# Weight steps carried by TensorE's product instead of ScalarE's bias, other shares for three engines, and rows for VectorE fetched in pairs

## The chip, the cores and the metric

The kernel runs on one core of a Trainium2 chip. The time is the device time of one execution in microseconds (us). Before the change it is 15,808.76 us, the median of three runs (15,803.55 to 15,808.91). In the prediction "can't be told from no change" means within 0.2%, some 32 us.

## The reference

One layer of a network over T = 8 x 2048 = 16,384 rows of D = 256 values: a graph layer (adjacency times the normalised rows, two dense layers of width 1024), and then a feed-forward layer whose costly part is a max-plus product:

```python
def blk_fn(xx):
    t = jnp.max(xx[:, None, :] + Wt[None, :, :], axis=-1) + bt      # T x 1024, a maximum over 256 terms
    z = t[:, :, None]
    cvx = jnp.max(z * sl_cvx[None] + of_cvx[None], axis=-1)
    ccv = jnp.min(z * sl_ccv[None] + of_ccv[None], axis=-1)
    return s * cvx + (1.0 - s) * ccv
trop = jax.lax.map(blk_fn, xb).reshape(T, FFN)
classical = jax.nn.gelu(xf @ Wc + bc, approximate=False)
g = jax.nn.sigmoid(xf @ Wg + bg)
out = (g * trop + (1.0 - g) * classical) @ Wd + bd
```

All of it is float32.

## The kernel before, in words

Five stages run one after the other: `stage_prepare`, `stage_gnn`, `stage_norm`, `stage_tropical`, `stage_ffn`. The change touches the first (slightly) and the fourth.

`stage_tropical` computes, for each of the 1024 features f and each of the 16,384 rows, the maximum over d of x[d] + w[f, d]. Features lie on the 128 partitions (8 tiles), rows lie along the free dimension. The rows are shared out among three engines that work at the same time:

- ScalarE has 6 blocks of A_WIDE = 970 rows. The maximum is a chain of ReLUs: with the differences of neighbouring d, m <- relu(m + (x[d] - x[d+1]) + (w[d] - w[d+1])). TensorE adds the difference of x to the chain in PSUM (`t_achain`, `a_pass`, line 980): its stationary operand `t_pick` selects one of 32 d, its moving operand `t_ax` holds the differences in three bf16 parts on 96 partitions. ScalarE (line 1027) then applies the ReLU in place, with the difference of w as its per-partition bias (`s.dw`).
- VectorE has 9 blocks of V_WIDE = 980 rows and takes two d in one instruction. TensorE's `v_pass` (line 995) adds differences of x and of w to the chain `t_vchain`; the differences of w come as three more rows of the stationary operand `t_vwt`, against rows of ones in `t_vx`. VectorE (line 1061) takes max(row + cut, chain), where the row of x is a full copy on all partitions (`t_row`, a ring of 8 rows that SyncE fills, line 843).
- GpSimd has the last GW = 16,384 - 6 x 970 - 9 x 980 = 1,744 rows and works without TensorE (lines 942 and 945).

A **pass** is the product for one chain and one step: two matmuls, of 512 columns and of the rest. Two chains g = 0, 1 (two feature tiles) alternate on each engine, so that while ScalarE or VectorE works on one, TensorE prepares the other. TensorE runs its passes in one fixed order, a **group** of seven: A A V A V A V, that is 4 passes for ScalarE and 3 for VectorE. There are 12,288 A passes and 9,216 V passes, so 3,072 groups. TensorE waits before an A pass for the ReLU on the same chain (`a_relued`), before a V pass for VectorE's maximum on the same chain (`v_maxed`).

SyncE issues nearly all transfers from one ordered program, clocked by `v_maxed`: for each unit of 16 d pairs it waits for and reloads 16 rows of the ring, one after the other, and then loads VectorE's weights for the next unit (`load_vwt`), a slice of `t_vx` and `t_ax`, and stores finished blocks.

Of the kernel before, what the change touches and what calls it, by code (L numbers as in the profile page):

```python
# [18 lines left out]
P = 128  # L19
F32 = mybir.dt.float32  # L20
BF16 = mybir.dt.bfloat16
# [11 lines left out]
A_WIDE, V_WIDE = 970, 980  # L33
# [19 lines left out]
class Shared:  # L53


    def __init__(self, nc, ctx, io):
# [20 lines left out]

        self.wp_d = dram("wp_scratch", [PARTS, 2, FT // 2 * (D // 2) + UNIT // 2, P], BF16)
# [12 lines left out]
    def hold_weights(self, ctx):  # L91

        self.wt = ctx.enter_context(self.nc.sbuf_tensor("wt", [P, self.FT, self.D + 1], F32))
        self.dw = ctx.enter_context(self.nc.sbuf_tensor("dw", [P, self.FT, self.D], F32))
        self.cut = ctx.enter_context(self.nc.sbuf_tensor("cut", [P, self.FT, self.D // 2], F32))
# [19 lines left out]
def stage_prepare(s):  # L115
# [3 lines left out]
    with ExitStack() as ctx:  # L119
# [7 lines left out]
        C3 = 1  # L127
        dwf = sb("p_dw", [P, FT, NQ])
# [10 lines left out]
        with nc.Block() as block:  # L139
            @block.sync  # L140
            def _(sp):
# [14 lines left out]
                for m in range(PARTS):  # L156
                    for g in range(2):
                        sp.dma_start(s.wp_d[m, g, 0:FT // 2 * NQ, :].rearrange("(n p) f -> p n f", p=NQ),
                                     part[:, m, 0].rearrange("p (n g f) -> p n g f", g=2, f=P)[:, :, g])\
                            .then_inc(ws_out, 16)  # L160
                        sp.dma_start(s.wp_d[m, g, FT // 2 * NQ:], part[0:UNIT // 2, m, 0, g * P:(g + 1) * P])\
                            .then_inc(ws_out, 16)
                sp.wait_ge(ws_out, 16 * PARTS * 2 * 2)
# [25 lines left out]
            def _(dve):  # L189
# [6 lines left out]
                dve.tensor_tensor(s.dw[:], s.wt[:, :, 0:D], s.wt[:, :, 1:D + 1], ALU.subtract)\  # L196
                    .then_inc(w_done, 1)
                dve.tensor_tensor(dwf[:, :, 0:1], s.wt[:, :, 0:1], s.wt[:, :, 1:2], ALU.subtract)\
                    .then_inc(w_done, 1)
                dve.tensor_tensor(dwf[:, :, 1:NQ - 1], s.wt[:, :, 1:D - 4:2], s.wt[:, :, 3:D - 2:2],  # L200
                                  ALU.subtract).then_inc(w_done, 1)
                dve.tensor_copy(dwf[:, :, NQ - 1:NQ], s.wt[:, :, D - 3:D - 2]).then_inc(w_done, 1)
# [544 lines left out]
def stage_tropical(s):  # L747
# [25 lines left out]
    UQ = UNIT // 2  # L773
    XR = 8
# [4 lines left out]
    with ExitStack() as ctx:  # L779
# [8 lines left out]
        pick = sb("t_pick", [SEL, UNIT, P], BF16)  # L788
# [13 lines left out]
        vwt_in = [sem("t_vwt_in0"), sem("t_vwt_in1")]  # L802
        row_in = [sem(f"t_row_in{r}") for r in range(XR)]
# [14 lines left out]
        with nc.Block() as block:  # L818
            @block.sync
            def _(sp):  # L820
# [10 lines left out]

                def load_vwt(n):
# [703 lines left out]
```

## Time and profile before

| what | value |
|---|---|
| time, median of 3 | 15,808.76 us |
| profiled execution: time, span | 15,809.44 us, 15,807.2 us |
| mean granted clock of TensorE | 0.98 |
| busy: TensorE matmul, VectorE, ScalarE, GpSimd | 89%, 89%, 92%, 76% of the span |
| memory traffic | 3,201 MB, mean 203 GB/s |
| `stage_tropical` | from about 1,413 us to about 13,366 us |

Busy shares are means over stages with different limits, so they don't say what the change is worth. The stage that the change touches fills three quarters of the span, and its engines are read there, in the steady part. TensorE's matmuls overlap each other, and their ends are modelled, so its busy time isn't its load; starts are read instead.

### The profile page before, as it was taken

The numbers are of one execution on the slowest core, as the hardware profiler recorded it, in microseconds if no ns is written. First come the engines' busy times: TensorE is split into PE (matmuls) and PEld (weight loads), VectorE is DVE, ScalarE is ACT, GpSimd is POOL, SyncE is SP. The second block draws the span as 40 slices with busy tenths as digits, with TensorE's granted clock in tenths as the row PEclk, the third lists the DMA queues.
The fourth block names the chain that finished last, engine by engine and source line by source line (L and its number), as shares of the span: only waits on it lengthen the run. The fifth ranks groups of instructions, "written<-read, shape, count | busy, mean of one in ns | idle before, by whom it ended". The sixth has DMA issues, their size and how long they took to land. (4 is left out here: it accounts for less than half of the span.)

```text
span 15807.2 us, 245409 instructions
## 1 busy us (share of the span) xinstructions
PE 14121.4 (89%) x53324; PEld 5039.8 (32%) x53324; DVE 14142.2 (89%) x12929; ACT 14604.6 (92%) x15112; POOL 11960.8 (76%) x4678
## 2 busy tenths in 40 slices
PE   8996999999989899899999999999999998898998
PEld 5663222222222222222222222222222222444444
DVE  7776999999999999999999999999999998999998
ACT  3446999999999999999999999999999999999998
POOL 2325999999999999999999999999999980000000
PEclk9997999999999999999999999999999999999999
DMA  1118777777777777777777777777777775111111
GB/s 54 46 43 301 241 250 248 251 245 244 250 247 252 242 246 251 247 247 257 248 247 244 249 250 247 247 246 249 249 248 244 247 245 187 47 48 52 47 50 43
DMA packets 1013209, 3201.02 MB, mean 203 GB/s; under 512 B 126871, under 2 KB 300631, under 8 KB 1012253
## 3 DMA queue, kind: packets, MB, share of 16 engines
q1 hardware_dynamic: 941564, 2725.82, 51.9%
q0 software_dynamic: 70784, 464.34, 7.7%
q8 instruction: 466, 7.63, 0.2%
q14 instruction: 395, 3.23, 0.1%
HBM read 3027.52 MB, written 162.19 MB: 202 GB/s over the span
## 5 line engine op out<-in xcount | busy, mean ns | idle before, releaser
L1027 ACT ACTIVATE t_achain<-t_achain,dw 128x970 f32<-128x970 f32 x12240 | 11780.1, 1061 | 133.8 <-PE t_achain L980 109.4
L1061 DVE SCALAR_TENSOR_TENSOR t_vchain<-t_row,cut,t_vchain 128x980 f32<-128x980 f32 x9144 | 10780.0, 1239 | 1071.3 <-PE t_vchain L995 1048.2
L980 PE MATMUL t_achain<-t_ax,t_pick 96*128 96x512 bf16 (+1 forms) x24576 | 7191.3, 374 | 1141.0 <-ACT t_achain L1027 1063.2
L942 POOL TENSOR_TENSOR t_grun<-t_grun,t_grow 128x1744 f32<-128x1744 f32 x2040 | 7887.9, 3867 | 6.7
L995 PE MATMUL t_vchain<-t_vx,t_vwt 128*128 128x512 bf16 (+1 forms) x18432 | 5385.2, 373 | 52.1 <-DMA t_vwt<-wp_scratch 15.5
L945 POOL TENSOR_SCALAR t_grun<-t_grun,wt 128x1744 f32<-128x1744 f32 x2040 | 3476.7, 1704 | 0.1
L980 PEld LDWEIGHTS t_achain<-t_ax,t_pick 96*128 96x128 bf16 x24576 | 1506.9, 97 | 6143.2 <-ACT t_achain L1027 6028.7
L995 PEld LDWEIGHTS t_vchain<-t_vx,t_vwt 128*128 128x128 bf16 x18432 | 1568.0, 98 | 2746.3 <-DVE t_vchain L1061 1370.3
L1248 PE MATMUL f_chain<-f_t,f_diag 128*128 128x512 f32 x1536 | 804.1, 649 | 246.2 <-ACT f_chain L1363 211.6
L1350 ACT ACTIVATE f_piece<-f_t,f_rel,coef 128x1024 f32<-128x1024 f32 x768 | 919.6, 1230 | 0.9 <-DVE f_ccv L1456 0.2
L340 POOL TENSOR_TENSOR g_sqa<-g_sq 128x512 f32<-128x512 f32 x32 | 40.6, 1268 | 671.4 <-ACT g_sq L470 671.4
L1344 ACT ACTIVATE f_piece<-f_t,f_dif 128x1024 f32<-128x1024 f32 x384 | 461.0, 1232 | 83.2 <-DVE f_cvx L1478 83.2
L1248 PEld LDWEIGHTS f_chain<-f_t,f_diag 128*128 128x128 f32 x1536 | 299.7, 203 | 646.8 <-ACT f_chain L1363 246.6
L389 PE MATMUL g_ps_h<-g_agg,g_w 128*128 128x512 f32 x1024 | 450.6, 598 | 58.2 <-ACT g_agg L453 58.2
L1231 PE MATMUL f_ps_h<-f_xT,f_wg 128*128 128x512 f32 x1024 | 484.2, 606 | 0.0
L1231 PE MATMUL f_ps_h<-f_xT,f_wc 128*128 128x512 f32 x1024 | 474.1, 596 | 0.0
L1266 PE MATMUL f_ps_o<-f_wd,f_cl 128*128 128x256 f32 x2048 | 473.9, 380 | 0.0
L409 PE MATMUL g_ps_y<-g_w,g_h 128*128 128x256 f32 x2048 | 459.5, 380 | 4.6 <-ACT g_h L481 4.6
L1266 PEld LDWEIGHTS f_ps_o<-f_wd,f_cl 128*128 128x128 f32 x2048 | 390.1, 190 | 79.0 <-issue 28.7
L409 PEld LDWEIGHTS g_ps_y<-g_w,g_h 128*128 128x128 f32 x2048 | 388.2, 191 | 70.6 <-issue 20.2
L470 ACT ACTIVATE g_sq<-g_h 128x512 f32<-128x512 f32 x256 | 161.4, 631 | 263.8 <-DVE g_h L565 216.0
L481 ACT ACTIVATE g_h<-g_h,rw 128x512 f32<-128x512 f32 x256 | 163.4, 711 | 234.0 <-DVE g_h L587 234.0
(128 smaller groups left out, 6694.4 us busy)
## 6 DMA issues: line engine op xcount, KB each, us to landing
t_row<-dx_scratch SPq DMA_DIRECT2D x4608, 490.0 KB, 4.6
t_grow<-dx_scratch POOLq DMA_DIRECT2D x256, 1744.0 KB, 10.3
f_t<-t_scratch SPq DMA_DIRECT2D x128, 512.0 KB, 3.5
t_vx<-dxs_scratch SPq DMA_DIRECT2D x885, 61.2 KB, 2.5
t_scratch<-t_vout SPq DMA_DIRECT2D x74, 490.0 KB, 4.0
t_ax<-dxs_scratch SPq DMA_DIRECT2D x597, 60.6 KB, 2.1
dxs_scratch<-n_part SPq DMA_DIRECT2D x96, 256.0 KB, 3.8
t_scratch<-t_aout SPq DMA_DIRECT2D x50, 485.0 KB, 5.4
```

The lines of the kernel that those rows point to most:

```text
L409: mm = pe.matmul(ps_y[:, t], h[:, par, f, t * P:(t + 1) * P], w2[:, f], start=(f == 0), stop=(f == FT - 1))
L942: pool.tensor_tensor(grun[:, f], old, src, ALU.add).then_inc(g_moved, 1)
L945: pool.tensor_scalar(grun[:, g], grun[:, g], BIG, s.wt[:, half * GF + g, e + 1:e + 2], ALU.min, ALU.max)\
L980: mm = pe.matmul(achain[g][:, lo:hi], pick[:, j, :], ax[0:SEL, u, lo:hi], start=(u == 0 and j == 0), stop=True, skip_group_check=True)
L995: mm = pe.matmul(vchain[g][:, lo:hi], vwt[g][:, n % 2, q, :], vx[:, u, lo:hi], start=(u == 0 and q == 0), stop=True, skip_group_check=True)
L1027: act.activation(achain[g][:, 0:AW], achain[g][:, 0:AW], ACT.Relu, bias=step)\
L1061: ins = dve.scalar_tensor_tensor(chain, row[:, r], cut, chain, ALU.max, ALU.max)
L1231: mm = pe.matmul(ps_h[:, slot, b * BANK:(b + 1) * BANK], w[:, c, f * P:(f + 1) * P], xT[:, par, c, b * BANK:(b + 1) * BANK], start=(c == 0 ...
L1248: mm = pe.matmul(chain[:, b * BANK:(b + 1) * BANK], diag[:, f, m], t[:, f % TR, b * BANK:(b + 1) * BANK], start=False, stop=True, skip_gro ...
L1266: mm = pe.matmul(ps_o[:, q % 2, k % OT], cl[:, par, f, k * P:(k + 1) * P], wd[:, f], start=False, stop=(f == FT - 1))
L1344: act.activation(piece[:, k % AR], ti, ACT.Relu, bias=dif[:, 2 * side + 1, f, p:p + 1], scale=dif[:, 2 * side, f, p:p + 1]).then_inc(piece ...
L1350: act.activation(piece[:, k % AR], ti, ACT.Identity, bias=rel[:, side, f, p:p + 1], scale=s.coef[:, 2 * side, f, p:p + 1]).then_inc(piece_ ...
```

## The change

**The weight steps.** ScalarE's ReLU loses its bias. The difference of w becomes three more rows (96 to 98) of the stationary operand, now `t_awt` (one for each of the two chains, 32 steps each) in place of the shared `t_pick`; `t_ax` gets rows of ones there, and the product contracts over all 128 partitions in place of 96. `stage_prepare` now splits 384 instead of 128 differences of w into bf16 parts (through TensorE, ScalarE and VectorE) and writes them to memory; SyncE loads 16 steps of `t_awt` at a time, four times for two A units. GpSimd clears and sets the rows of ones of `t_ax` too before TensorE may start.

**The shares.** A_WIDE 970 to 976, V_WIDE 980 to 992, so GpSimd's share falls from 1,744 to 1,600 rows. The numbers of passes stay.

**The rows.** SyncE fetches two rows of the ring in one transfer, once both have been used, in place of one row once it has been used; VectorE waits for a pair.

```diff
-A_WIDE, V_WIDE = 970, 980
+A_WIDE, V_WIDE = 976, 992
...
-        C3 = 1
-        dwf = sb("p_dw", [P, FT, NQ])
+        C3 = DH + 1
+        dwf = sb("p_dw", [P, FT, D + NQ])
...
                 for m in range(PARTS):
                     for g in range(2):
+                        for c in range(DH):
+                            sp.dma_start(s.ws_d[m, g, 0:FT // 2 * D, :].rearrange("(n p) f -> p n f", p=D)
+                                         [c * P:(c + 1) * P], part[:, m, c].rearrange("p (n g f) -> p n g f", g=2, f=P)
+                                         [:, :, g]).then_inc(ws_out, 16)
+                        sp.dma_start(s.ws_d[m, g, FT // 2 * D:], part[0:UNIT, m, 0, g * P:(g + 1) * P]).then_inc(ws_out, 16)
...
-        pick = sb("t_pick", [SEL, UNIT, P], BF16)
+        awt = [sb(f"t_awt{g}", [P, UNIT, P], BF16) for g in range(2)]
...
+                def load_awt(n, half):
+
+                    at = (n // NU % (FT // 2)) * D + n % NU * UNIT + half * HA
+                    for g in range(2):
+                        sp.dma_start(awt[g][SEL:ROWS, half * HA:(half + 1) * HA, :], s.ws_d[:, g, at:at + HA, :])\
+                            .then_inc(awt_in[half], 16)
...
-                    with sp.Fori(0, UQ // XR) as i:
-                        m = sp.snap(n + i * (2 * XR))
-                        for r in range(XR):
-                            sp.wait_ge(v_maxed, m + (2 * r + 2))
-                            sp.dma_start(row[:, r], s.dx_d[ds(i * (2 * XR) + (2 * (q + r) + 1), 1), ds(v_begin(b), VW)]
-                                         .rearrange("a t -> (a t)").partition_broadcast(P)).then_inc(row_in[r], 16)
+                    at = sp.snap(v_begin(b))
+                    for r in range(0, XR, 2):
+                        sp.wait_ge(v_maxed, n + (2 * r + 4))
+                        sp.dma_start(row[:, r:r + 2], s.dx_d[2 * (q + r) + 1:2 * (q + r) + 4:2, ds(at, VW)]
+                                     .partition_broadcast(P)).then_inc(row_in[r // 2], 16)
...
+                    rows(b, n, u * UQ + half * XR)
+                    if half == 0:
+                        load_vwt(Q * NU + u + 1)
+                        if kk == 0:
+                            load_awt(R * NU + au, 1)
+                        elif kk == 1:
+                            load_awt(R * NU + au + 1, 0)
...
                     elif kk == 1:
+                        load_awt(R * NU + au + 1, 1)
                         load_ax(a1, au)
...
+                    elif kk == 2:
+                        load_awt(R * NU + au + 2, 0)
...
-                pool.memset(vx[SEL:P], 0.0).then_inc(pad_done, 1)
-                pool.wait_ge(pad_done, 1)
-                pool.memset(vx[SEL:ROWS], 1.0).then_inc(pad_done, 1)
-                pool.wait_ge(pad_done, 2)
+                for n, x in enumerate((vx, ax)):
+                    pool.memset(x[SEL:P], 0.0).then_inc(pad_done, 1)
+                    pool.wait_ge(pad_done, 2 * n + 1)
+                    pool.memset(x[SEL:ROWS], 1.0).then_inc(pad_done, 1)
+                    pool.wait_ge(pad_done, 2 * n + 2)
...
+                        if j % HA == 0 and g == 0:
+                            pe.wait_ge(awt_in[j // HA], aw + n * 32)
                         pe.wait_ge(a_relued, na + (p + 1))
...
-                            mm = pe.matmul(achain[g][:, lo:hi], pick[:, j, :], ax[0:SEL, u, lo:hi],
+                            mm = pe.matmul(achain[g][:, lo:hi], awt[g][:, j, :], ax[:, u, lo:hi],
...
-                                act.activation(achain[g][:, 0:AW], achain[g][:, 0:AW], ACT.Relu, bias=step)\
-                                    .then_inc(a_relued, 1)
+                                act.activation(achain[g][:, 0:AW], achain[g][:, 0:AW], ACT.Relu).then_inc(a_relued, 1)
...
-                        dve.wait_ge(row_in[r], seen)
+                        if r % 2 == 0:
+                            dve.wait_ge(row_in[r // 2], seen)
```

ScalarE, the head of the chain's loop, before. `dw` is the table of weight steps; the ISA row computes the address of its column and carries the wait.

```order
L1027 ISA [waits t_a_summed]
L1027 ACTIVATE t_achain<-t_achain,dw 128x970
L1021 REGISTER_ALU
L1027 ISA [waits t_a_summed]
L1027 ACTIVATE t_achain<-t_achain,dw 128x970
```

The same place after:

```order
L1053 ACTIVATE t_achain<-t_achain 128x976 [waits t_a_summed]
L1048 REGISTER_ALU
L1053 ACTIVATE t_achain<-t_achain 128x976 [waits t_a_summed]
L1048 REGISTER_ALU
L1053 ACTIVATE t_achain<-t_achain 128x976 [waits t_a_summed]
```

The ReLU has one operand less, and the wait has moved from the address row to the ReLU itself.

SyncE, the second unit of a round, the end of its rows and what follows, before. `t_row` is VectorE's ring, `t_vwt` its weights, `t_vx` its differences.

```order
L842 REGISTER_ALU
L843 ISA [waits t_v_maxed]
L843 DMA t_row<-dx_scratch 128x980
L839 REGISTER_ALU
L839 COMPARE_AND_BRANCH
L835 DMA t_vwt<-wp_scratch 3x2048 x2
L828 ISA
L828 DMA t_vx<-dxs_scratch 32x980
```

The same place after, the first half of that unit. `t_awt` is ScalarE's new weight operand.

```order
L854 REGISTER_ALU
L855 ISA [waits t_v_maxed]
L855 DMA t_row<-dx_scratch 128x2x992
L848 DMA t_vwt<-wp_scratch 3x2048 x2
L842 DMA t_awt<-ws_scratch 3x2048 x2
L834 ISA
L834 DMA t_vx<-dxs_scratch 32x992
```

The weights of the next unit now follow the first 8 of the 16 rows instead of all 16, behind them stand the two transfers for ScalarE's weights, and four row transfers of two rows take the place of eight of one.

## Rows read from the trace of the kernel before

**Rows 1.** Groups of instructions, 2,000 to 12,000 us: busy, mean of one, idle before.
```profile
L1027 ACT ACTIVATE t_achain<-t_achain,dw 128x970 f32<-128x970 f32 x10267 | 9881.1, 1061 | 80.8 <-PE t_achain L980 61.3 <-issue 19.0
...
L1061 DVE SCALAR_TENSOR_TENSOR t_vchain<-t_row,cut,t_vchain 128x980 f32<-128x980 f32 x7671 | 9043.5, 1239 | 882.1 <-PE t_vchain L995 881.4
```
**Rows 2.** Waits, 2,000 to 12,000 us: total, times, longest.
```profile
DVE t_vchain L1061 <- PE t_vchain L995: 881.4, 2589, 7.5
ACT t_achain L1027 <- PE t_achain L980: 61.3, 53, 6.8
```
**Rows 3.** Busy time by stretch: PE, PEld, DVE, ACT, POOL, granted clock, DMA.
```profile
13000.00:13100.00 100.00, 90.73 (x364) 25.69 (x364) 91.85 (x79) 100.00 (x105) 0.00 (x0) 1.00 0.63 214
```
**Rows 4.** Timeline at 13,350 us: start, length, engine, work, idle before.
```profile
13350.13 0.59 PE L980 MATMUL t_achain<-t_ax,t_pick 96*128 96x512 bf16 x2 [0.35 <-ACT t_achain L1027]
13350.55 0.58 PE L995 MATMUL t_vchain<-t_vx,t_vwt 128*128 128x512 bf16 x2
...
13351.28 3.54 DVE L1061 SCALAR_TENSOR_TENSOR t_vchain<-t_row,cut,t_vchain 128x980 f32<-128x980 f32 x3 [0.27 <-PE t_vchain L995]
...
13353.97 0.58 PE L980 MATMUL t_achain<-t_ax,t_pick 96*128 96x512 bf16 x2 [0.38 <-ACT t_achain L1027]
```
**Rows 5.** Timeline at 6,008 us: a ReLU that starts after its product.
```profile
6007.31 0.58 PE L980 MATMUL t_achain<-t_ax,t_pick 96*128 96x512 bf16 x2
...
6008.07 1.04 ACT L1027 ACTIVATE t_achain<-t_achain,dw 128x970 f32<-128x970 f32 x1
...
6009.18 0.58 PE L980 MATMUL t_achain<-t_ax,t_pick 96*128 96x512 bf16 x2
```
**Rows 6.** Timeline at 6,002 us: VectorE back to back, and the product after.
```profile
6001.66 1.25 DVE L1061 SCALAR_TENSOR_TENSOR t_vchain<-t_row,cut,t_vchain 128x980 f32<-128x980 f32 x1 [0.23 <-PE t_vchain L995]
...
6002.81 1.24 DVE L1061 SCALAR_TENSOR_TENSOR t_vchain<-t_row,cut,t_vchain 128x980 f32<-128x980 f32 x1
...
6002.96 0.59 PE L995 MATMUL t_vchain<-t_vx,t_vwt 128*128 128x512 bf16 x2
```
**Rows 7.** Timeline of ScalarE, stage_norm: no bias, PSUM source.
```profile
1219.47 1.02 ACT L705 ACTIVATE n_xT<-n_ps 128x1024 f32<-128x1024 f32 x1 [0.97 <-DMA dxs_scratch<-n_part]
1220.39 1.02 ACT L707 ACTIVATE n_dxT<-n_ps 128x1024 f32<-128x1024 f32 x1
```
**Rows 8.** Groups of ScalarE with PSUM source, whole span.
```profile
L1310 ACT ACTIVATE f_cl<-f_ps_h,bc 128x1024 f32<-128x1024 f32 x128 | 141.4, 1105 | 4.1 <-PE f_ps_h L1231 3.3
...
L707 ACT ACTIVATE n_dxT<-n_ps 128x1024 f32<-128x1024 f32 x32 | 32.6, 1019 | 1.4 <-PE n_ps L690 1.3
...
L446 ACT ACTIVATE g_adjT<-g_ps_t 128x256 f32<-128x256 f32 x64 | 20.7, 371 | 2.9 <-DVE g_adjT L525 2.9
```
**Rows 9.** Timeline of stage_prepare.
```profile
13.13 1.97 PE L174 MATMUL p_psw<-ident,p_dw 128*128 128x128 f32 x8 [13.13 <-DVE p_dw L202]
...
15.13 1.02 ACT L180 ACTIVATE p_part<-p_psw 128x1024 bf16<-128x1024 f32 x1 [13.11 <-PE p_psw L174]
...
16.19 1.23 DVE L207 TENSOR_TENSOR p_rest<-p_psw,p_part 128x1024 f32<-128x1024 f32 x1 [1.92 <-ACT p_part L180]
...
25.27 0.50 SPq L161 DMA_DIRECT2D wp_scratch<-p_part  x1
```
**Rows 10.** Timeline of the start of stage_tropical.
```profile
1419.74 6.63 POOL L911 MEMSET t_vx<- 3x7840 bf16 x1
...
1426.81 1.79 PE L980 MATMUL t_achain<-t_ax,t_pick 96*128 96x512 bf16 x4 [26.60 <-POOL t_vx L911]
...
1444.14 0.99 PE L995 MATMUL t_vchain<-t_vx,t_vwt 128*128 128x512 bf16 x2 [15.54 <-DMA t_vwt<-wp_scratch]
```
**Rows 11.** Landing of the row transfers; transfers by line; memory traffic.
```profile
DMA to landing us min/median/max: 3.2/4.6/18.8
...
t_row<-dx_scratch SPq DMA_DIRECT2D x4608, 490.0 KB, 4.6
t_grow<-dx_scratch POOLq DMA_DIRECT2D x256, 1744.0 KB, 10.3
```

More of the change, by code:

```diff
@@ L773, in stage_tropical @@
     UQ = UNIT // 2
+    HA = UNIT // 2
     XR = 8
@@ L801, in stage_tropical @@
         vx_in = [sem("t_vx_in0"), sem("t_vx_in1"), sem("t_vx_in2")]
-        vwt_in = [sem("t_vwt_in0"), sem("t_vwt_in1")]
-        row_in = [sem(f"t_row_in{r}") for r in range(XR)]
+        awt_in, vwt_in = [sem("t_awt_in0"), sem("t_awt_in1")], [sem("t_vwt_in0"), sem("t_vwt_in1")]
+        row_in = [sem(f"t_row_in{r}") for r in range(XR // 2)]
         a_summed, a_relued, v_summed, v_maxed = sem("t_a_summed"), sem("t_a_relued"), sem("t_v_summed"), sem("t_v_maxed")
@@ L857, in store_a, with unit @@
                         sp.dma_start(s.t_d[f0:f0 + P, ds(a * AW + A_WIDE, AW)], aout[g][:]).then_inc(a_out[g], 16)
-                def unit(c, i, k):
+                def unit(c, i, k, half):
                     Q, u, blk, kk = 3 * i + k // NU, k % NU, k // 3, k % 3
@@ L892, in _ @@
                         for k in range(3 * NU):
-                            with sp.Fori(c, c + 1) as here:
-                                unit(here, i, k)
+                            for half in range(2):
+                                with sp.Fori(c, c + 1) as here:
+                                    unit(here, i, k, half)
                 store_a(NA - 1, 3, NA * 4 * PASSES)
@@ L898, in _ @@
                 for half in range(2):
+                    sp.wait_ge(awt_in[half], (NA * 4 * NU + 1 - half) * 32)
                     sp.wait_ge(vwt_in[half], (NV * 4 * (NU // 2) + 1 - half) * 32)
@@ L1013, in _, with unit @@
                 act.sem_inc(a_relued, 2)
-                def unit(r, pair, u):
+                def unit(r, u):
                     n = act.snap(r * PASSES + u * (2 * UNIT))
@@ L1019, in unit @@
                         for g in range(2):
-                            step = s.dw[:, ds(pair * 2 + g, 1), ds(u * UNIT + j, 1)].rearrange("p a b -> p (a b)")
                             act.wait_ge(a_summed, n + (2 * j + g + 1))
@@ L1023, in unit @@
                                 act.wait_ge(a_out[g], r * 16 + 16)
[L1024 to L1035 removed]
+                                act.activation(aout[g][:], achain[g][:, 0:AW], ACT.Identity).then_inc(a_relued, 1)
+                            else:
+                                act.activation(achain[g][:, 0:AW], achain[g][:, 0:AW], ACT.Relu).then_inc(a_relued, 1)
+                with act.Fori(0, NA * 4) as r:
+                    with act.Fori(0, NU - 1) as u:
+                        unit(r, u)
+                    unit(r, NU - 1)
             @block.vector
```

65 lines of the change are left out of this document (29 added, 36 removed).

## The prediction

> **What bounds the kernel now.** I read the groups of instructions over 10,000 us of steady work first. ScalarE's ReLU is busy for 9,881 of them and idle before it for 81; VectorE's maximum has 882 us idle before it, nearly all put down to the product it needs [rows 1]. The list of waits says the same from the other side: VectorE waited 2,589 times for TensorE, ScalarE 53 times [rows 2]. After GpSimd has finished, from 13,000 us on, ScalarE is busy for all of 100 us and VectorE for 92 [rows 3]; so GpSimd ends more than 300 us before the stage does, and giving it fewer rows (8% less) gains nothing in itself.
>
> The timeline then gives the pace. The first A pass of a group starts at 13,350.13, that of the next at 13,353.97: a group of 4 A and 3 V passes takes 3.84 us [rows 4], so one ReLU takes 0.96 us, and 3,072 groups take 11,796 us. VectorE starts two maxima 1.15 us apart when it isn't held up [rows 6]; three of them need 3.45 us of the 3.84. ScalarE's own pace is the bound, and VectorE waits because TensorE's fixed order lets it go no faster than ScalarE.
>
> **The change, part by part: the ReLU.** No ReLU without a bias stands in the trace, but ScalarE's copies out of PSUM do, without a bias, 1,024 columns: two of them start 0.92 us apart and last 1.02 us [rows 7]. The groups give the price of a bias operand (1,105 ns with, 1,019 ns without, both 128x1024 from PSUM) as 0.086 us, and of a column ((1,019 - 371) / 768) as 0.84 ns [rows 8]. So the new pace by the copies is 0.92 - 48 x 0.00084 = 0.88 us for 976 columns; from the ReLU itself, 0.96 + 0.005 (6 more columns) - 0.086 = 0.88 us. I take 0.88. The bounds: 0.965, if the operand was hidden behind the instruction before it, and 0.86, if writing to PSUM saves some more. The wait moves into the ReLU and an address row goes; I cost both at nothing, since ScalarE's busy intervals already touch.
>
> The Trainium skill, "ScalarE: Activation LUTs", section "What ACT_TABLE_LOAD costs", gives 186 ns + 0.833 ns a column without pointer operands, 93 ns more for each one, and an overlap of 93 ns between neighbours. On the operand the trace agrees (86 ns). On the level it doesn't quite: by the Trainium skill 970 columns with a bias would pace at 0.995 us, the trace has 0.96. By the Trainium skill the new ReLU would last 1.00 us and pace at 0.91, and the loop below would take 3.73 us; the measured rows are used instead.
>
> **What is late next.** With 0.88, ScalarE needs 3.52 us for a group. VectorE gets 12 more columns, at 1.2 ns at most (1.23 us for 1,024 columns [rows 9]) some 0.013 us: 1.163 us each, 3.49 us a group. If engines' own paces were all, 3.52 would be it. But each chain also has a loop through TensorE, and TensorE keeps its order. The links, from starts:
> - from the start of a pass to the start of its consumer: 0.76 us for A (6,007.31 to 6,008.07) [rows 5], 0.73 us for V (13,350.55 to 13,351.28) [rows 4]
> - the consumer's own time: the ReLU 1.04 us [rows 5], after the change 1.04 - 0.086 + 0.005 = 0.96; the maximum 1.25, then 1.26 us [rows 6]
> - from its end to the next pass on that chain: 0.07 us (6,009.11 to 6,009.18) [rows 5] and 0.05 us (6,002.91 to 6,002.96) [rows 6]
> - from one pass to the next behind it in TensorE's order: 0.42 us (13,350.13 to 13,350.55) [rows 4]
>
> From an A pass to the second A pass after it, on the same chain, that is 0.76 + 0.96 + 0.07 = 1.79 us, about twice 0.88: this alone gives 3.58 us a group. For V it is 0.73 + 1.26 + 0.05 = 2.04 us. The longest loop mixes the two, because a V pass that comes late stands in front of an A pass. Over two groups: V to the next V on its chain (2.04), the A pass behind it (0.42), through its ReLU and the following one to the A pass three further on (1.79 + 0.88), to the next A on that chain (1.79), and the V pass behind it (0.42). These steps advance exactly 14 places in the order. The sum is 7.34 us, 3.67 us a group. The same loop before was 2.02 + 0.42 + 1.87 + 0.96 + 1.87 + 0.42 = 7.56, 3.78 us a group, under the 3.84 of ScalarE itself, which agrees with its few waits. So the loop takes over as the bound, and about half of what the bias costs comes back: 3.84 - 3.67 = 0.17 us, times 3,072 = 522 us less. An error of 0.03 us in each of the three consumer latencies moves the loop by 0.09 in two groups, 138 us in all.
>
> The wider passes are inside this: 992 instead of 980 columns is 1% of a 0.42 us step. The product over 128 instead of 96 rows has the same number of columns, and A and V passes, which differ in just that, both take 0.58 us [rows 4].
>
> **The weight transfers.** 768 transfers of 12 KB more. SyncE issues each half at least 22 A passes (20 us) before TensorE needs it, and a row transfer 40 times as large lands in 4.6 us at the median [rows 11]. I cost them at nothing; if they were late, TensorE would wait in front of both engines.
>
> **The rows in pairs.** A pair is fetched when both rows are used, so it has the time of the other 6 rows, 12 maxima or 4 groups: 14.7 us, where a single row had 16 maxima, 20.5 us. A row of 490 KB lands in 4.6 us at the median, GpSimd's 1,744 KB in 10.3 [rows 11]. A pair of 992 KB then takes 5 to 9 us, and up to 6 us are spare. What stands behind a waiting row on SyncE (weights, slices of `t_vx` and `t_ax`) waits up to 1.2 us longer, with 20 us in hand. Cost and gain: nothing. But one row landed only 18.8 us after its issue [rows 11], so this cover is thinner than before.
>
> **Preparation.** 16 more transposes at 1.97 / 8 us are 3.9 us; twice 2,048 more columns on ScalarE at 0.84 ns are 3.5; twice as many on VectorE at 1.2 ns 4.9; 18 more transfers to issue at 0.5 us are 9. Nothing lies beside them, since the stage ends with those transfers [rows 9]: 21 us. At the start of the tropical stage, two more memsets at 6.63 us stand on GpSimd before TensorE may begin. But its first V pass waited for its weights until 1,444 anyway [rows 10], so of the 13.3 us I take 8. Together +29 us.
>
> **The sum** against the profiled execution's 15,809.4 us (0.7 above the median of the runs, so nothing is to be converted): -522 + 21 + 8 = -493, hence 15,316 us. The restarts at the ends of rounds (ScalarE's idle time of 81 us in 10,000 [rows 1]) stay as they are.
>
> **Rivals.**
> 1. The loop doesn't bind as hard as I think: the ends of products are modelled, and ScalarE may take a product up faster than 0.76 us when it is the one in need (that row comes from one late pass, and ScalarE was hardly held up by it). Then the engines' paces rule, 3.52 us: -983 + 29, 14,855 us; halfway, 3.60 us, 15,101. For it: VectorE's 0.73 is a real wait, and is smaller. Against it: 0.76 is a start to start, and leaves hardly any room. 13%.
> 2. Late pairs. If each of GpSimd's 256 transfers [rows 11] pushes one pair out so that VectorE stands for 1 us, that is +256: 15,572 us. For it, the thinner cover; against it, 5 us spare and 8% less for GpSimd to fetch. 11%.
> 3. The bias operand is hidden when ReLUs follow closely, since an instruction's start overlaps the end of the one before. Then the ReLU paces at 0.965 us, a group takes 3.86: +61 + 29, 15,899 us, slower. It decides if dropping the operand saves less than 0.015 us a ReLU. For it: no row has PSUM to PSUM without a bias. Against it: copies without a bias overlap their neighbour by the same 0.1 us (1.02 long, 0.92 apart [rows 7]), so the overlap isn't the operand's. 6%.
> 4. It does what it says but the two loops and the rest eat all of it, within 32 us of before: 2%.
>
> The forecast has 68%, with its own range 15,200 to 15,450. To hold 8 in 10 I reach into rivals 1 and 2: 15,110 to 15,580. Faster by over 0.2% (32 us, about what can be told apart): 0.92; within it 0.02; slower 0.06.
>
> **What would show it.** In the profile after: ReLUs that last 0.96 to 0.97 us; A passes of neighbouring groups 3.67 us apart; ScalarE now with idle time put down to TensorE, some 4% of the steady part, and VectorE with less than the 9% of before; no idle time of VectorE put down to `t_row` but at the start; the graph stage starting 21 us later. Wrong if ScalarE still has no idle time (then pace and operand were misjudged), or if both engines show none (rival 1).

## The result and the profile after

The changed kernel takes 15,076.25 us (median of 4 runs, 15,075.04 to 15,079.71), the kernel before 15,806.31 beside it: a ratio of 0.9539, 95% interval 0.9522 to 0.9555. The forecast was 15,316 us, with a range of 15,110 to 15,580; the measured time lies 34 us below the range. The profiled execution took 15,075.04 us with a span of 15,073.0, against 15,809.44 and 15,807.2 before; the mean granted clock is 0.98 in both.

The groups of instructions over the same 10,000 us of steady work, which answer to [rows 1] (busy, mean ns of one, idle before and its releasers):

```profile
L1053 ACT ACTIVATE t_achain<-t_achain 128x976 f32<-128x976 f32 x10944 | 9728.1, 989 | 236.8 <-PE t_achain L1008 92.6
L1086 DVE SCALAR_TENSOR_TENSOR t_vchain<-t_row,cut,t_vchain 128x992 f32<-128x992 f32 x8176 | 9620.5, 1251 | 305.1 <-PE t_vchain L1023 274.5
```

In the same time 10,944 ReLUs fit instead of 10,267. ScalarE now has gaps, 237 us of them, and VectorE's have shrunk from 882 to 305. The list of waits, as [rows 2]:

```profile
PE t_achain L1008 <- ACT t_achain L1053: 311.6, 1410, 0.4
DVE t_vchain L1086 <- PE t_vchain L1023: 274.5, 1115, 7.1
PE t_vchain L1023 <- DVE t_vchain L1086: 267.4, 1272, 0.5
ACT t_achain L1053 <- PE t_achain L1008: 92.6, 181, 6.3
```

No engine is the bound by itself: TensorE waits for both, and VectorE waits about once every two groups. After GpSimd has ended, VectorE and ScalarE are both busy for 98 of 100 us, where [rows 3] had 92 and 100 (busy us of PE, PEld, DVE, ACT, POOL, granted clock, DMA):

```profile
12300.00:12400.00 100.00, 92.11 (x381) 28.59 (x386) 97.55 (x84) 98.26 (x112) 0.00 (x0) 1.00 0.72 234
```

ScalarE's timeline (start, length, number merged in a row, idle before) shows the pace over a long stretch, and the end of a round of 128 groups:

```profile
2869.03 1.87 ACT L1051 ACTIVATE t_aout<-t_achain 128x976 f32<-128x976 f32 x2
2870.76 3.64 ACT L1053 ACTIVATE t_achain<-t_achain 128x976 f32<-128x976 f32 x4
2874.57 57.72 ACT L1053 ACTIVATE t_achain<-t_achain 128x976 f32<-128x976 f32 x64 [0.17 <-PE t_achain L1008]
...
3331.95 1.87 ACT L1051 ACTIVATE t_aout<-t_achain 128x976 f32<-128x976 f32 x2
```

From 2,874.57 to 3,331.95 there are 506 ReLUs: 0.9039 us each, 3.616 us a group. The same stretch of the kernel before:

```profile
2931.80 2.05 ACT L1024 ACTIVATE t_aout<-t_achain,dw 128x970 f32<-128x970 f32 x2
2935.71 3.92 ACT L1027 ACTIVATE t_achain<-t_achain,dw 128x970 f32<-128x970 f32 x4 [1.87 <-issue]
2940.23 487.06 ACT L1027 ACTIVATE t_achain<-t_achain,dw 128x970 f32<-128x970 f32 x506 [0.60 <-PE t_achain L980]
```

506 ReLUs here take 487.06 us; without the last one's own 1.04 us that is 505 steps of 0.9624, 3.850 us a group. (The 3.84 of [rows 4] is one gap, rounded.)

The steady part is (3.850 - 3.616) x 3,072 = 719 us shorter. From the start of VectorE's first maximum to the start of its last one the stage went from 11,919.0 us (1,446.09 to 13,365.1) to 11,184.0 (1,470.81 to 12,654.8), 735 less; the other 16 are the ends of rounds, where every second one had ScalarE stand for 1.9 us and slow passes after it, and now has no gap. Preparation is 19.85 us longer, the start of the stage 4.9, and what follows the start of the last maximum is 23.9 us shorter (2,442.1 to 2,418.2). Sum: -735.0 + 19.85 + 4.9 - 23.9 = -734.2, and the spans differ by 734.2.

**The loop that now sets the pace.** The timeline over one period of two groups, from starts; how many instructions a row merges depends on the stretch asked for:

```profile
12605.71 7.05 DVE L1086 SCALAR_TENSOR_TENSOR t_vchain<-t_row,cut,t_vchain 128x992 f32<-128x992 f32 x6 [0.18 <-PE t_vchain L1023]
...
12607.45 1.13 PE L1008 MATMUL t_achain<-t_ax,t_awt 128*128 128x512 bf16 x4
...
12608.07 0.97 ACT L1053 ACTIVATE t_achain<-t_achain 128x976 f32<-128x976 f32 x1
...
12610.67 1.87 ACT L1053 ACTIVATE t_achain<-t_achain 128x976 f32<-128x976 f32 x2
...
12611.72 0.58 PE L1008 MATMUL t_achain<-t_ax,t_awt 128*128 128x512 bf16 x2 [0.22 <-ACT t_achain L1053]
...
12612.14 0.58 PE L1023 MATMUL t_vchain<-t_vx,t_vwt 128*128 128x512 bf16 x2
...
12612.94 3.57 DVE L1086 SCALAR_TENSOR_TENSOR t_vchain<-t_row,cut,t_vchain 128x992 f32<-128x992 f32 x3 [0.18 <-PE t_vchain L1023]
...
12614.26 0.59 PE L1023 MATMUL t_vchain<-t_vx,t_vwt 128*128 128x512 bf16 x2 [0.20 <-DVE t_vchain L1086]
...
12614.68 1.13 PE L1008 MATMUL t_achain<-t_ax,t_awt 128*128 128x512 bf16 x4
```

Read it as a circle from the A pass at 12,607.45 to the one at 12,614.68. Its ReLU starts at 12,608.07, 0.62 us later. Three ReLUs further on, at 12,610.67 (0.868 us apart: ScalarE's pace when it isn't held), one ends and releases the A pass at 12,611.72. The V pass behind it starts 0.42 us later, its maximum 0.80 us after that, and 1.32 us on, when the maximum is done, the next V pass on that chain starts, with the A pass behind it after 0.42. Sum: 0.62 + 2.60 + 1.05 + 0.42 + 0.80 + 1.32 + 0.42 = 7.23 us for two groups, 3.616 us for one, which is the measured pace.

### The profile page after: what moved, and what is told of

It reads as the page before. It is cut to its first block and busy times, and to the rows that moved or that the text cites. A ratio compares the mean times of both kernels' runs of the same rounds, so it can differ in the third digit from the quotient of the medians.

```text
span 15073.0 us, 222559 instructions
## 1 busy us (share of the span) xinstructions
PE 13619.4 (90%) x52476; PEld 5160.0 (34%) x53340; DVE 14129.7 (94%) x12931; ACT 13702.0 (91%) x15112; POOL 11113.3 (74%) x4680
## 5 line engine op out<-in xcount | busy, mean ns | idle before, releaser
L1053 ACT ACTIVATE t_achain<-t_achain 128x976 f32<-128x976 f32 x12240 | 10880.6, 989 | 310.7 <-PE t_achain L1008 149.5
L1086 DVE SCALAR_TENSOR_TENSOR t_vchain<-t_row,cut,t_vchain 128x992 f32<-128x992 f32 x9144 | 10760.1, 1251 | 365.1 <-PE t_vchain L1023 300.5
L1008 PE MATMUL t_achain<-t_ax,t_awt 128*128 128x464 bf16 (+1 forms) x24084 | 7012.3, 373 | 617.4 <-ACT t_achain L1053 348.0
L968 POOL TENSOR_TENSOR t_grun<-t_grun,t_grow 128x1600 f32<-128x1600 f32 x2040 | 7273.8, 3566 | 6.7
L1023 PE MATMUL t_vchain<-t_vx,t_vwt 128*128 128x480 bf16 (+1 forms) x18060 | 5325.0, 375 | 351.1 <-DVE t_vchain L1086 311.4
L1008 PEld LDWEIGHTS t_achain<-t_ax,t_awt 128*128 128x128 bf16 x24576 | 1643.5, 97 | 5003.2 <-ACT t_achain L1053 4518.8
L971 POOL TENSOR_SCALAR t_grun<-t_grun,wt 128x1600 f32<-128x1600 f32 x2040 | 3232.1, 1584 | 0.1
```

The source lines that it names most:

```text
L968: pool.tensor_tensor(grun[:, f], old, src, ALU.add).then_inc(g_moved, 1)
L971: pool.tensor_scalar(grun[:, g], grun[:, g], BIG, s.wt[:, half * GF + g, e + 1:e + 2], ALU.min, ALU.max)\
L1008: mm = pe.matmul(achain[g][:, lo:hi], awt[g][:, j, :], ax[:, u, lo:hi], start=(u == 0 and j == 0), stop=True, skip_group_check=True)
L1023: mm = pe.matmul(vchain[g][:, lo:hi], vwt[g][:, n % 2, q, :], vx[:, u, lo:hi], start=(u == 0 and q == 0), stop=True, skip_group_check=True)
L1053: act.activation(achain[g][:, 0:AW], achain[g][:, 0:AW], ACT.Relu).then_inc(a_relued, 1)
L1086: ins = dve.scalar_tensor_tensor(chain, row[:, r], cut, chain, ALU.max, ALU.max)
```

## The experiments

### ScalarE's operand: does it set the pace, and does the new path cost anything?

**shares_only** is the kernel before with the new shares alone:

```
-A_WIDE, V_WIDE = 970, 980
+A_WIDE, V_WIDE = 976, 992
```

> The kernel before with the new shares alone (976 and 992 rows; the ReLU keeps its bias, rows one at a time). Theory (ScalarE's own pace bounds it): 0.965 us for a ReLU, 3.86 us for a group, so 15,806 + 0.02 x 3,072 = about 15,870 us, and GpSimd ends 1,000 us before the stage. Rival (the wider passes make the loop through TensorE's order bind already): more than 15,900 us, with ScalarE waiting for TensorE hundreds of times.

Measured: 15,902.67 us, ratio 1.0056 (1.004 to 1.0073). The time is 3 us past the 15,900 that the rival named, but the rival's sign is missing: ScalarE waited for TensorE 56 times in 10,000 us, against 53 before. A longer ReLU makes it slower, while GpSimd's last row comes at 12,103 instead of 12,963 us and gives nothing back. So the new shares aren't a gain but the use of one made elsewhere. The ReLU's pace, 0.966 us, is as expected; the 32 us above the expectation lie at the 24 ends of rounds, which grew by 1.2 us each (a round of 512 ReLUs takes 500.1 us instead of 497.0).

**no_bias_old_shares** is the kernel before without the operand, **no_bias_new_shares** the same with the new shares:

```
-  act.activation(achain[g][:, 0:AW], achain[g][:, 0:AW], ACT.Relu, bias=step)\
+  act.activation(achain[g][:, 0:AW], achain[g][:, 0:AW], ACT.Relu)\
```

> The kernel before, the ReLU without its bias (the differences of w are left out of ScalarE's chains), shares 970 and 980, rows one at a time. Theory: groups of about 3.59 us, so ScalarE and VectorE finish near 12,600 us, but GpSimd's 1,744 rows last to about 12,970 and end the stage: 15,806 - 396 = about 15,410 us, ScalarE idle at the end. Rival (GpSimd isn't near the end, or the groups stay at the 3.67 us of the prediction): with 3.67, ScalarE ends near 12,850, the time is the same 15,410, but the steady groups are 3.67 us apart.

> The kernel before with the new shares and the ReLU without its bias (the differences of w are left out of ScalarE's chains); no weight transfers, product over 96 rows, rows one at a time. Theory (operand and address row are the whole gain; weight transfers, pairs and the 128-row product cost nothing while running): groups of 3.62 us, and 25 us less than the changed kernel's 15,076 for preparation and start, 15,050 us. Rival (the pairs, or the thinner SyncE program, bring part of the gain): 15,100 us or more, with waits of VectorE for t_row.

Measured: 15,429.71 us (0.9756, 0.974 to 0.9772) and 15,079.08 us (0.9535, 0.952 to 0.9551). With the old shares the chains ended at 12,574 us, but GpSimd's rows only at 12,981, when the last of them was sent off:

```profile
L942 POOL TENSOR_TENSOR t_grun<-t_grun,t_grow x15: 3843/3844/3844, 12899.4 to 12974.9; 128x1744 f32<-128x1744 f32 x15
L945 POOL TENSOR_SCALAR t_grun<-t_grun,wt x13: 1706/1706/1707, 12903.2 to 12969.4; 128x1744 f32<-128x1744 f32 x13
```

(its instructions after 12,900 us, minimum, median and maximum in ns, first and last start). Without new shares GpSimd is the bound and 350 us are lost. With them, the stage takes 11,183.9 us, the changed kernel's 11,184.0. So everything that brings the step into TensorE's product (128 contracted rows instead of 96, 768 more weight transfers, the pairs) costs the steady part nothing, as forecast. Its stage starts 23 us earlier, since preparation and start are shorter, but 25 us more stand behind it; more on that below.

**static_bias** is the changed kernel with an operand put back, a column of zeros at a fixed address:

```
-  act.activation(achain[g][:, 0:AW], achain[g][:, 0:AW], ACT.Relu)
+  act.activation(achain[g][:, 0:AW], achain[g][:, 0:AW], ACT.Relu, bias=s.wt[:, 0, D:D + 1])
```

> The changed kernel with a bias operand back on the ReLU, but always the same column (of zeros), so that no address row stands before it and the wait stays on the ReLU. It separates operand and address row. Theory (the operand sets ScalarE's pace, the address row only the time from a product to its ReLU): pace 0.868 + 0.09 = 0.96 us, ScalarE bounds it again, 3.84 to 3.86 us a group, 15,800 to 15,860 us, hardly a wait of ScalarE. Rival (the address row sets the pace): the ReLU stays at 0.87 us and the time near 15,080 us.

Measured: 15,818.63 us, 1.0002 (0.9993 to 1.0012): the whole gain is gone.

ScalarE's timeline over one round:

```profile
2474.90 490.42 ACT L1053 ACTIVATE t_achain<-t_achain,wt 128x976 f32<-128x976 f32 x508 [0.18 <-PE t_achain L1008]
```

With the last one's own 1.05 us taken off, that is (490.42 - 1.05) / 507 = 0.965 us a ReLU, against 0.868 where the changed kernel's ScalarE isn't held. The operand itself costs ScalarE 0.097 us an instruction; that its address came from a register doesn't matter for the pace. Rival 3 (the operand is hidden) is out.

### The address row: latency between product and ReLU

In the kernel before, each ReLU had a row of its own on ScalarE's queue that worked out the operand's address and carried the wait for the product. I had costed its removal at nothing. To try it without the operand, two kernels let the ReLU read 945 columns from column j; in the first j is a constant, in the second a register that is zero is added (it comes from a loop of one turn, put around ScalarE's units), which brings the address row back:

```
 offset_static:  act.activation(achain[g][:, 0:AW - 31], achain[g][:, j:j + AW - 31], ACT.Relu)
 offset_row:     act.activation(achain[g][:, 0:AW - 31], achain[g][:, ds(zero + j, AW - 31)], ACT.Relu)
```

> Control for the next run. The changed kernel with a ReLU that reads 945 columns of the chain from column j on (j the step, a fixed number in each instruction), so 31 columns narrower; the values of ScalarE's chains are not the reference's. Theory: four ReLUs in the loop of 7.23 us, 0.026 us less each, 0.10 us in two groups, 160 us less than 15,076: 14,915 us. Rival (reading at odd columns costs ScalarE time): more.

> The same, but the start column is j plus a register that holds zero, so that an address row stands before each ReLU and carries the wait, as in the kernel before; no bias operand. It puts back the one link that the prediction kept: 0.76 us from an A pass to its ReLU. Theory (the address row costs 0.10 to 0.14 us of latency, the pace of 0.87 us stays): the predicted loop (2.11 + 0.42 + 1.78 + 0.84 + 1.78 + 0.42 = 7.35) binds, 3.65 to 3.68 us a group, 250 to 350 us more than the control: about 15,200 us. Rival (the row costs nothing when ScalarE waits anyway, and 0.76 us was misread): the same time as the control.

Measured: 14,923.38 us (0.9439, 0.9424 to 0.9453) and 15,131.27 us (0.9571, 0.9556 to 0.9585). ScalarE's timeline, first offset_static, then offset_row:

```profile
6029.39 6.97 ACT L1053 ACTIVATE t_achain<-t_achain 128x945 f32<-128x945 f32 x8 [0.16 <-PE t_achain L1008]
6036.52 6.97 ACT L1053 ACTIVATE t_achain<-t_achain 128x945 f32<-128x945 f32 x8 [0.15 <-PE t_achain L1008]
```

```profile
6007.21 6.98 ACT L1053 ACTIVATE t_achain<-t_achain 128x945 f32 x8 [0.25 <-PE t_achain L1008]
6014.43 6.98 ACT L1053 ACTIVATE t_achain<-t_achain 128x945 f32 x8 [0.25 <-PE t_achain L1008]
```

Eight ReLUs last the same, 6.97 and 6.98 us; the wait between two such blocks is 0.10 us longer, the period 7.23 instead of 7.13. So the row costs no time of the engine, only latency once per loop. 0.10 x 1,536 = 154 us; the stage is 203 us longer. ScalarE also stands for 34 us in 10,000 without a releaser, at round ends, which it doesn't in the other kernel; that makes up most of the rest. The two times differ by 208 us where I had expected 250 to 350, so the row is cheaper than I thought, but it isn't free.

The same latency can be read directly where the stage begins, at an early A pass of each kernel whose ReLU was waiting for it; the products last 1.01 or 1.02 us in all four. The kernel before, then the changed kernel, static_bias and offset_row:

```profile
1444.94 1.01 PE L980 MATMUL t_achain<-t_ax,t_pick 96*128 96x512 bf16 x2
...
1446.14 1.04 ACT L1027 ACTIVATE t_achain<-t_achain,dw 128x970 f32<-128x970 f32 x1 [16.10 <-PE t_achain L980]
```

```profile
1460.83 1.02 PE L1008 MATMUL t_achain<-t_ax,t_awt 128*128 128x512 bf16 x2
...
1461.88 0.97 ACT L1053 ACTIVATE t_achain<-t_achain 128x976 f32<-128x976 f32 x1 [0.61 <-PE t_achain L1008]
```

```profile
1465.00 1.02 PE L1008 MATMUL t_achain<-t_ax,t_awt 128*128 128x512 bf16 x2
...
1466.06 1.05 ACT L1053 ACTIVATE t_achain<-t_achain,wt 128x976 f32<-128x976 f32 x1 [0.44 <-PE t_achain L1008]
```

```profile
1464.24 1.02 PE L1008 MATMUL t_achain<-t_ax,t_awt 128*128 128x512 bf16 x2
...
1465.39 0.94 ACT L1053 ACTIVATE t_achain<-t_achain 128x945 f32 x1 [0.64 <-PE t_achain L1008]
```

From start to start that is 1.20 and 1.15 us with the row, 1.05 and 1.06 without. static_bias has the operand without the row and is as quick as the changed kernel: latency goes with the row, pace with the operand.

### Which engine the loop leans on

Two kernels leave 48 columns out of every pass of one side, ahead of products and consumer, so that one engine has spare time:

```
 narrow_a:  -  hi = min(lo + BANK, AW)      narrow_v:  -  hi = min(lo + BANK, VW)
            +  hi = min(lo + BANK, AW - 48)            +  hi = min(lo + BANK, VW - 48)
```

> The changed kernel with ScalarE's products and ReLUs 48 columns narrower (those rows of its blocks are left out; transfers as before). Theory (the loop of 7.23 us over two groups holds four ReLUs, 0.04 us less each, a pass 0.02 less in latency and 0.02 in its step): 0.20 us less in two groups, 307 us in all: 14,770 us. Rival A (ScalarE's own pace bounds): 4 x 0.04 a group, 490 us less, 14,585 us. Rival B (VectorE's own pace bounds): unchanged, 15,076.

> The changed kernel with VectorE's products and maxima 48 columns narrower (those rows of its blocks are left out; transfers as before). Theory (the loop holds one maximum, 0.05 us less, and 0.04 us of a V pass): 0.09 us less in two groups, 138 us in all: 14,940 us. Rival A (ScalarE's own pace bounds): unchanged. Rival B (VectorE's own pace bounds): 3 x 0.05 a group, 460 us less, 14,615 us.

Measured: 14,790.85 us (0.9354, 0.9339 to 0.937) and 14,953.38 us (0.9459, 0.9443 to 0.9475). Both are faster than the changed kernel, by 285 and 123 us, which no single bound would allow. With the narrow A passes it is VectorE that stops waiting (77 us in 10,000 instead of 275). ScalarE's timeline there:

```profile
6134.41 56.14 ACT L1053 ACTIVATE t_achain<-t_achain 128x928 f32<-128x928 f32 x64 [0.16 <-PE t_achain L1008]
6190.72 56.13 ACT L1053 ACTIVATE t_achain<-t_achain 128x928 f32<-128x928 f32 x64 [0.16 <-PE t_achain L1008]
```

64 ReLUs in 56.3 us are 3.52 a group, and since VectorE hardly waits, this is its own pace, with its address row in place. The narrow V passes give back less, as VectorE's waits stay (435 us, 1,355 times).

**static_cut** takes the address row from VectorE: the scalar of its maximum, which should follow the place in the loops, is read from a fixed one. (In the loop this instruction is max(max(row, cut), chain); only the last step of a chain adds row and cut.)

```
-  cut = s.cut[:, ds(p * 2 + g, 1), ds(k * XR + r, 1)].rearrange("p a b -> p (a b)")
+  cut = s.cut[:, g, r:r + 1]
```

> The changed kernel with VectorE's scalar operand always from the same few columns, at a fixed address (the values of cut are left out), so that no address row stands before its maximum and the wait stays on the instruction, as it now does on ScalarE. Theory (an address row before an instruction adds about 0.14 us to the time from the product to its consumer, and the bound is a loop of 7.23 us over two groups that passes VectorE once): the V pass to the maximum falls from 0.80 to about 0.66 us, the group from 3.618 to 3.55 us, 215 us less: 14,860 us. Rival (the row costs no latency, the 0.80 us is the semaphore's and VectorE's own): 15,076 us unchanged.

Measured: 14,812.03 us, 0.9367 (0.9351 to 0.9383); the stage takes 10,920.9 us, 263 less.

ScalarE's timeline:

```profile
2459.35 380.80 ACT L1053 ACTIVATE t_achain<-t_achain 128x976 f32<-128x976 f32 x432
```

432 ReLUs without a gap, 0.881 us each, 3.525 us a group, and both engines' waits for TensorE are down to round ends (75 and 82 us in 10,000). The maximum lasts what it did, 1,252 ns, and the 3.525 us are VectorE's own pace of narrow_a, so VectorE's row too cost only latency. Where VectorE does wait for its product in this kernel, that can be read:

```profile
2398.23 0.58 PE L1023 MATMUL t_vchain<-t_vx,t_vwt 128*128 128x512 bf16 x2
...
2398.85 1.26 DVE L1086 SCALAR_TENSOR_TENSOR t_vchain<-t_row,cut,t_vchain 128x992 f32<-128x992 f32 x1 [0.22 <-PE t_vchain L1023]
```

From pass to maximum that is 0.62 us, against 0.80 in the changed kernel. The row stood for 0.18 us, more than the 0.14 of the theory, and that is what the two groups lost (7.23 to 7.05). With it gone, the loop is no longer above the engines' own paces.

### The pairs

**single_rows** brings the rows one at a time, as before:

```
-  for r in range(0, XR, 2):
-      sp.wait_ge(v_maxed, n + (2 * r + 4))
-      sp.dma_start(row[:, r:r + 2], s.dx_d[2 * (q + r) + 1:2 * (q + r) + 4:2, ds(at, VW)]
+  for r in range(XR):
+      sp.wait_ge(v_maxed, n + (2 * r + 2))
+      sp.dma_start(row[:, r], s.dx_d[2 * (q + r) + 1:2 * (q + r) + 2, ds(at, VW)]
...
```

> The changed kernel with rows fetched one at a time again, each when it is used. Theory (the pairs have no effect, both ways): 15,076 us within 15. Rival (pairs relieve SyncE or the transfers): 15,110 us or more, with waits of VectorE for t_row or of TensorE for weights. Rival (pairs shorten the cover): 15,050 us or less.

Measured: 15,075.34 us, 0.9533 (0.9517 to 0.9549), and 11,182.3 us for the stage: no effect either way. In the changed kernel, as in [rows 11]:

```profile
t_row<-dx_scratch SPq DMA_DIRECT2D x2304, 992.0 KB, 5.6
t_grow<-dx_scratch POOLq DMA_DIRECT2D x256, 1600.0 KB, 9.6
```

A pair landed after 5.6 us at the median, at the slowest 20.5; VectorE waited for `t_row` only at the start (29.8 us). Rival 2 is out.

### A version that keeps static_cut's gain

A kernel that computes everything has to bring the scalars to a fixed place first. Here VectorE copies the scalars of the next 16 maxima, 128x16 numbers, into a small tile with two halves, and the loop's body is doubled. (16 maxima are five and a third groups, and there are 577 copies in all; the "four groups" and the 2,304 and 768 x 3 copies of the second expectation below are miscounts.)

```
+  def stage_cut(par, p, k):
+      dve.tensor_copy(cutb[:, par], s.cut[:, ds(p * 2, 2), ds(k * XR, XR)]).then_inc(cut_in[par], 1)
...
-  cut = s.cut[:, ds(p * 2 + g, 1), ds(k * XR + r, 1)].rearrange("p a b -> p (a b)")
+  cut = cutb[:, par, g, r:r + 1]
```

> The changed kernel, complete, with VectorE's scalar operands copied ahead into a small tile with fixed addresses (one copy of 128x16 for 16 maxima, two buffers), so that no address row stands before a maximum. Theory: the 264 us that the fixed operand gave, less the copies, 1,152 or 576 of about 0.2 us on VectorE, of which the slack hides a part: 14,830 to 14,930 us, faster than both kernels. Rival (the copies fall into the loop each time and the longer loop body costs restarts): 15,000 us or more.

Measured: 20,775.53 us, 1.3138 (1.312 to 1.3156). None of my theories had this. The groups of VectorE over 2,000 to 12,000 us:

```profile
L1077 DVE COPY t_cutb<-cut 128x16 f32 x234 | 5280.3, 22565 | 0.0
L1102 DVE SCALAR_TENSOR_TENSOR t_vchain<-t_row,t_cutb,t_vchain 128x992 f32<-128x992 f32 x3705 | 4418.4, 1251 | 319.9 <-PE t_vchain L1027 311.0
```

The copy of 16 numbers a partition stands 22.6 us. It does so only while GpSimd works (its last row was at 12,109 us). VectorE's timeline at 5,100 and at 12,200 us:

```profile
5090.87 15.56 DVE L1102 SCALAR_TENSOR_TENSOR t_vchain<-t_row,t_cutb,t_vchain 128x992 f32<-128x992 f32 x13 [1.20 <-PE t_vchain L1027]
5106.34 21.39 DVE L1077 COPY t_cutb<-cut 128x16 f32 x1
```

```profile
12208.90 0.17 DVE L1077 COPY t_cutb<-cut 128x16 f32 x1
12208.98 18.82 DVE L1102 SCALAR_TENSOR_TENSOR t_vchain<-t_row,t_cutb,t_vchain 128x992 f32<-128x992 f32 x16
```

The same instruction takes 0.17 us once GpSimd has ended. While GpSimd works, nearly all copies end at one place of its program. These are GpSimd's rows around the end of the copy above, at 5,127.73 us:

```profile
5124.15 3.54 POOL L972 TENSOR_TENSOR t_grun<-t_grun,t_grow 128x1600 f32<-128x1600 f32 x1
...
5129.22 0.77 POOL L950 DMA_DIRECT2D t_grow<-dx_scratch  x1
```

The copy ends with GpSimd's last TENSOR_TENSOR before a transfer that GpSimd issues every 41.6 us. So do 236 of the 248 copies up to 12,109 us, and 225 of them outlast eight of GpSimd's instructions. So VectorE gets on by 16 maxima in 41.6 us, where the changed kernel takes 19.3, and the stage goes at the pace of GpSimd's transfers. The next kernel, **cut_staged_reduce**, does the same copy with another instruction, a maximum over an axis of one element:

```
-  dve.tensor_copy(cutb[:, par], s.cut[:, ds(p * 2, 2), ds(k * XR, XR)])
+  dve.tensor_reduce(cutb[:, par], s.cut[:, ds(p * 2, 2), ds(k * XR, XR)]
+                    .rearrange("p a (b o) -> p a b o", o=1), mybir.AxisListType.X, ALU.max)
```

> As cut_staged (VectorE's scalars of four groups copied ahead into a small tile at a fixed address), but the copy of 128x16 numbers is a TENSOR_REDUCE over an axis of one element instead of a COPY. In cut_staged the COPY stood a median of 21.4 us (up to 111 us) while GpSimd was busy, and about 0.4 us after GpSimd had ended. Theory: it is the COPY's form that waits for GpSimd, not small instructions on VectorE as such; the reduction stands under 0.5 us, its 192 a graph-set and 2,304 in all find VectorE's idle time in part, and the time is static_cut's 14,812 plus at most half of 768x3 x 0.2 us and the doubled loop body: 14,830 to 14,930, below both kernels. Rival 1: any instruction that reads the cut table and writes SBUF waits for GpSimd: again about 20,800. Rival 2: the reduction is short, but it and its wait fall into the loop between maximum and product each fourth group, 0.4 us each: 14,812 + 768 x 0.4 = 15,120.

Measured: 14,822.43 us (median of 5, 14,818.74 to 14,831.35), 0.9373 (0.936 to 0.9386), which is 254 us less than the changed kernel by the medians.

The groups of VectorE over the same 10,000 us:

```profile
L1102 DVE SCALAR_TENSOR_TENSOR t_vchain<-t_row,t_cutb,t_vchain 128x992 f32<-128x992 f32 x8371 | 9849.2, 1251 | 75.6 <-PE t_vchain L1027 69.3 <-DMA t_row<-dx_scratch 5.1
L1077 DVE TENSOR_REDUCE t_cutb<-cut 128x16 f32 x527 | 85.8, 163 | 0.0
```

163 ns each, with GpSimd as busy as ever. (After GpSimd's end the copies of cut_staged took 0.17 us, not the 0.4 of the expectation.) The stage takes 10,922.5 us, 1.6 more than static_cut's, and the medians differ by 10 us: moving the scalars is as good as free, and this kernel beats both the kernel before and the changed one.

## Why the prediction was wrong in size

The direction and the bound that takes over were right. The time was 240 us too high and outside the range, since one link of the new loop was taken over from the old one though the change shortens it. By the steps of the prediction:

- **What bounds the kernel before** (ScalarE's own pace): right. static_bias, which has that pace again, has the old time again.
- **The ReLU's new time, 0.88 us**: ScalarE's pace when it isn't held is 0.868, so a little better, and it isn't what decides. The ReLU lasts 0.97 to 1.0 us, forecast 0.96 to 0.97. The price of the operand came out as 0.097 us, from the copies I had 0.086.
- **"A loop through TensorE takes over as the bound"**: right. The two engines' waits and the sum of 7.23 us above show it; narrow_a and narrow_v show that both sides are in it. But I had this loop at 7.34, and here the prediction fails.
- **"The wait moves into the ReLU and an address row goes; I cost both at nothing, since ScalarE's busy intervals already touch"**: this is the step that failed. Touching intervals show that the row takes none of ScalarE's time; they say nothing of the time from a product to the ReLU that waits for it. I took 0.76 us for that link from a row of the kernel before, where the row stands in it, and used it twice in a loop in which the row is gone. After, it is 0.62. The offset pair measures 0.10 us of it with the operand out of play, the start of the stage 0.10 to 0.15. The 0.73 us for a V pass was one row too: in the trace before, the maxima that wait start 0.73 and 0.80 us after their pass in turn, and 0.80 is what the loop has. With 0.62 twice in my own loop it comes to 7.06, plus 0.07 for a maximum taken up after 0.80 instead of 0.73 us: 7.13, and then another loop, with one A link and the three ReLUs between, is the longest at 7.23. (By the prediction's terms that one would be 7.31; the link takes 0.14 off it and the ReLUs' pace 0.04, and the slower V link and a ReLU of 1.05 to its release instead of 1.03 put 0.10 on.) Measured: 3.616 instead of 3.67 us a group, (3.67 - 3.616) x 3,072 = 166 us.
- **The pace before, 3.84 us**: read from one gap. Over 506 ReLUs it is 3.850, 31 us more to gain.
- **"The restarts at the ends of rounds stay as they are"**: they shrank by 16 us. offset_row has such gaps again and offset_static has not, which ties them to the address row; how, no run shows.
- **Weight transfers, rows in pairs, 128 contracted rows: nothing.** Right: no_bias_new_shares and single_rows.
- **Preparation, 21 us**: 19.85. The rows that answer to [rows 9] are

```profile
13.20 4.52 PE L179 MATMUL p_psw<-ident,p_dw 128*128 128x128 f32 x24 [13.20 <-DVE p_dw L207]
...
20.52 3.36 DVE L212 TENSOR_TENSOR p_rest<-p_psw,p_part 128x3072 f32<-128x3072 f32 x1 [6.17 <-ACT p_part L185]
...
45.11 0.50 SPq L166 DMA_DIRECT2D wp_scratch<-p_part  x1
```

  24 transposes took 4.52 us where I had 5.9, the last transfer left 19.84 us later. **Start of the stage, 8 us**: 4.9.
- **Not in the sum at all**: the stages behind the tropical one are 23.9 us shorter, though their code isn't changed. The list of waits over the whole span, before and then after:

```profile
PE f_chain L1248 <- ACT f_chain L1363: 211.6, 39, 10.9
```

```profile
PE f_chain L1273 <- ACT f_chain L1388: 183.4, 39, 5.9
```

The same 39 waits, 28 us less. The changed kernel and all made from it have 2,418 to 2,422 us there; the kernel before, shares_only and no_bias_new_shares have 2,442 to 2,445, whatever their shares and ReLU (in no_bias_old_shares GpSimd ends the stage, so it can't be compared), so it goes with the rest of the program and not with the pace of the stage. Why is open.

Together 166 + 31 + 16 + 1 + 3 + 24 = 241 us, against the 240 between forecast and median. That the sum closes so well is in part luck: its terms are rounded, and 0.01 us in the group is 31 us. Rival 1 said that the loop would bind less because ScalarE takes a product up faster than 0.76 us, and its halfway point was 15,101. ScalarE did, but not for the reasons that the rival gave (modelled ends, an engine in need): offset_row has ScalarE in need and the old row, and there the link is 0.70 us, against 0.61 in offset_static. So I had doubted it, and believed it, for the wrong reasons. The question to ask wasn't whether 0.76 us leaves room, but whether the change alters what that time is made of.

The signs that I had named: idle time of ScalarE rose to 2.4% of the steady part (forecast 4%), VectorE's fell to 3%, no wait for `t_row` but at the start, the graph stage 20 us later. All went the way that was forecast; the miss showed in the pace of the A passes, 3.616 instead of 3.67, and in ScalarE's smaller idle time.

## What to carry to other kernels

An operand whose address comes from a register costs in two places: the operand lengthens the engine's instruction, and the row that works out the address lengthens the time between the producer and this instruction. The first counts while the engine is the bound, the second as soon as a loop between engines is, so after the first is removed, remove the second on the other engines of the loop. When a link of a loop is taken from the profile before, list what stands inside it and strike out what the change removes; and read a pace from a long merged row, not from one gap.

## What the runs showed of the hardware

- A pointer operand on ScalarE: 0.965 us a ReLU with, 0.868 without, at 976 columns in PSUM. The Trainium skill, "ScalarE: Activation LUTs", section "What ACT_TABLE_LOAD costs", has 93 ns for such an operand; the trace agrees, with 97. By its other figures the ReLU would last 1.00 us and follow each 0.91; the trace has 0.97 to 1.0 and 0.868.
- The address row: 0.10 us (offset pair) to 0.15 us (start of the stage, before against after) of latency and no time of the engine on ScalarE; on VectorE 0.18 us (0.80 to 0.62 from pass to maximum, static_cut), whose removal was worth 263 us in this stage, 0.09 us a group.
- A COPY of 128x16 numbers in SBUF on VectorE stood 21.4 us at the median and up to 111 us while GpSimd was busy without a break, and 0.17 us after; a TENSOR_REDUCE of the same numbers took 0.16 us while GpSimd was busy, and the maxima of 1,251 ns didn't change. This agrees with the Trainium skill, "SBUF — State Buffer", section "Who interferes with whom": copies can enter a mode that takes the pair of ports shared with GpSimd, exclusively, and a reduction can't. That the ports are the cause isn't shown by a run of its own; what is shown is that the instruction's form and a busy GpSimd decide. The words of the Trainium skill there are that the loser waits for the other's instruction. Here GpSimd's last 3.6 us at most, and most copies were passed over by eight of them in a row, until GpSimd came to the end of its work on one transfer; the copies range from 0.4 to 111 us. Why the turn comes there isn't shown.
